# Where the causal mask of a small-head attention is applied: TensorE on the scores, or GpSimd on the probabilities

## What was changed

Scores of diagonal steps go to the exponential without a mask. After it GpSimd sets the probabilities above the diagonal to zero, for two heads at a time, and the product of that step waits for these selects. The products for the maxima keep their mask. GpSimd's other duties in the causal stage (splitting the maxima, the last product of a block, the power of the norm) are laid between the selects. The constant `neg2t`, its load and its cast are gone.

```diff
@@ -230,9 +230,18 @@
                 n = max(n, na + (nb - na) * (u - a) // (b - a))
         return n
 
+    def max_step(self, pk):
+
+        rows = [u for u, row in enumerate(self.halves) if any(item[0] == "scores" and item[1] == pk for item in row)]
+        return rows[-1] // 2 if rows else -1
+
     def first_col(self, s):
         pk, kt = self.steps[s]
         return P * max(0, kt - TPB * self.packs[pk][0]) if self.causal else 0
+
+    def diagonals(self, s):
+
+        return sum(self.on_diagonal(n) for n in range(s))
 
     def on_diagonal(self, s):
         pk, kt = self.steps[s]
@@ -286,6 +295,7 @@
             sem(n) for n in ("sums_in", "inverse_ready", "inverse_out", "inverse_in"))
         split_step, split_done, shift_in = sem("split_step"), sem("split_done"), [sem(f"shift_in{p}") for p in range(NPACK)]
         s_ready, exp_done, av_done = sem("s_ready"), sem("exp_done"), sem("av_done")
+        cleared = sem("cleared") if causal else None
         od_done, gathered, finished = sem("od_done"), [sem(f"gathered{p}") for p in range(NPACK)], sem("finished")
 
         def probs(e, lo, hi_):
@@ -442,8 +452,17 @@
                     if s + 1 < NOP:
                         rotate(s + 1)
                     split_low(s)
-                pool.wait_ge(consts_set, 3)
-                for pk in range(NPK):
+                def clear_above(s):
+
+                    c = plan.first_col(s)
+                    heads_of = cs[:, s % 2, :].rearrange("p (j q) -> p j q", q=BLK)
+                    for i in range(2):
+                        block_ = heads_of[:, 2 * i:2 * i + 2, c:c + P]
+                        pool.wait_ge(exp_done, HPP * s + 2 * (i + 1))
+                        pool.affine_select(out=block_, in_=block_, compare_op=ALU.is_ge, fill=0.0, base=0,
+                                           pattern=[[0, 2], [1, P]], channel_multiplier=-1).then_inc(cleared, 1)
+
+                def split_maxima(pk):
                     u = pk % 2
                     pool.wait_ge(mx_ready, pk + 1)
                     if pk >= 2:
@@ -456,19 +475,43 @@
                     pool.wait_ge(split_step, 3 * pk + 3)
                     pool.tensor_tensor(mterm[:, u, :, :, 2], mrest[:, :, :], mterm[:, u, :, :, 1],
                                        ALU.subtract).then_inc(split_done, 1)
-                    pool.wait_ge(split_done, pk + 1)
-                    if pk == NPK - 1:
+
+                def finish(k):
+                    for p in range(NPACK):
+                        pool.wait_ge(gathered[p], 16 * 2 * HPP * (k + 1))
+                    pool.wait_ge(inverse_in, 16 * HEADS * (k + 1))
+                    pool.tensor_tensor(OT[:, q_cols(order[k], 0, BLK)], num[:, 0, :], rden[:, :], ALU.mult).then_inc(finished, 1)
+
+                pool.wait_ge(consts_set, 3)
+                if causal:
+                    for pk in range(NPK):
+                        if plan.max_step(pk) < 0:
+                            split_maxima(pk)
+                    for s in range(NS):
+                        if plan.on_diagonal(s):
+                            clear_above(s)
+                        for pk in range(NPK):
+                            if plan.max_step(pk) == s:
+                                split_maxima(pk)
+                        for k in range(NB - 1):
+                            if s == min(plan.first[NPACK * (k + 1)] + FINISH + 3, NS - 1):
+                                finish(k)
                         for n in front.early:
-                            front.power(pool, n)
-                    if pk == 2 and tokens:
-                        pool.wait_ge(tokens_in, 16)
-                        front.add_bias(pool)
-                    for k in range(NB - 1):
-                        if pk == (NPK - 1 if causal and k == NB - 2 else NPACK * (k + 1) + 1):
-                            for p in range(NPACK):
-                                pool.wait_ge(gathered[p], 16 * 2 * HPP * (k + 1))
-                            pool.wait_ge(inverse_in, 16 * HEADS * (k + 1))
-                            pool.tensor_tensor(OT[:, q_cols(order[k], 0, BLK)], num[:, 0, :], rden[:, :], ALU.mult).then_inc(finished, 1)
+                            if s == (plan.last_max + front.WHEN["turn"][n]) // 2 - 2:
+                                front.power(pool, n)
+                else:
+                    for pk in range(NPK):
+                        split_maxima(pk)
+                        if pk == NPK - 1:
+                            pool.wait_ge(split_done, NPK)
+                            for n in front.early:
+                                front.power(pool, n)
+                        if pk == 2:
+                            pool.wait_ge(tokens_in, 16)
+                            front.add_bias(pool)
+                        for k in range(NB - 1):
+                            if pk == NPACK * (k + 1) + 1:
+                                finish(k)
                 for n in front.early:
                     front.keep_early(pool, n)
                 front.scatter(pool, 0)
@@ -520,19 +563,18 @@
                             if t == TERMS - 1 and i % 2:
                                 mm.then_inc(place_ready, 1)
 
-                def mask(banks, cols, neg, ready, each):
+                def mask(slot, cols):
 
                     for m in range(2):
                         for half in range(2):
                             rows = slice(HALF * half, HALF * (half + 1))
-                            mm = pe.matmul(ps[:, banks[half], cols], core.ident2[rows, m, :], neg[rows, m, :],
+                            mm = pe.matmul(ps[:, 2 * slot + half, cols], core.ident2[rows, m, :], core.neg2[rows, m, :],
                                            start=False, stop=(m == 1), skip_group_check=True)
-                            if m == 1 and (each or half == 1):
-                                mm.then_inc(ready, 1)
+                    mm.then_inc(max_ready, 1)
 
                 def turn(pk, bank):
                     if opening and pk == 0:
-                        pe.wait_ge(opening.cast, 4)
+                        pe.wait_ge(opening.cast, 3)
                     pe.wait_ge(split_done, pk + 1)
                     for qt in range(TPB):
                         mm = pe.matmul(ps[0:TR, bank, qt * P:(qt + 1) * P],
@@ -560,7 +602,7 @@
                                        KS[rows, 2 * p + i, c * BLK:c * BLK + width], start=True, stop=not diagonal,
                                        skip_group_check=True)
                     if diagonal:
-                        mask((2 * slot, 2 * slot + 1), slice(width - P, width), core.neg2, max_ready, False)
+                        mask(slot, slice(width - P, width))
                     else:
                         mm.then_inc(max_ready, 1)
 
@@ -568,21 +610,15 @@
                     pk, kt = plan.steps[s]
                     qb, p = plan.packs[pk]
                     c, e0 = plan.first_col(s), HPP * s + 2 * i
-                    diagonal = plan.on_diagonal(s)
                     if kt == 0 and i == 0:
                         wait_shift(pe, pk)
                     for half in range(2):
                         entry = ("exp", e0 + half)
                         wait_bank(pe, entry)
                         rows = slice(HALF * half, HALF * half + ROWS)
-                        mm = pe.matmul(ps[:, plan.bank(entry), c:BLK], KS[rows, 2 * p + i, kt * P:(kt + 1) * P],
-                                       QS[rows, 2 * p + i, q_cols(qb, c, BLK - c)], start=True, stop=not diagonal,
-                                       skip_group_check=True)
-                        if not diagonal:
-                            mm.then_inc(s_ready, 1)
-                    if diagonal:
-                        mask([plan.bank(("exp", e0 + half)) for half in range(2)], slice(c, c + P), core.neg2t,
-                             s_ready, True)
+                        pe.matmul(ps[:, plan.bank(entry), c:BLK], KS[rows, 2 * p + i, kt * P:(kt + 1) * P],
+                                  QS[rows, 2 * p + i, q_cols(qb, c, BLK - c)], start=True, stop=True,
+                                  skip_group_check=True).then_inc(s_ready, 1)
 
                 def product(s, half):
 
@@ -594,7 +630,10 @@
                             pe.wait_ge(bank_zeroed, 1)
                         if kt == 0 and pk:
                             pe.wait_ge(od_done, pk)
-                        pe.wait_ge(exp_done, HPP * (s + 1))
+                        if plan.on_diagonal(s):
+                            pe.wait_ge(cleared, 2 * plan.diagonals(s + 1))
+                        else:
+                            pe.wait_ge(exp_done, HPP * (s + 1))
                     if a >= b:
                         return
                     last = kt == plan.key_tiles(qb) - 1
...
```

(12 more changed lines are left out.)

## The program it belongs to

```python
def _attn(x, ln_w, ln_b, conv_w, attn_w, proj_w, n_head):      # n_head = 16, T = 2048, D = 8
    ...
    q = q * cos + _rotate_half(q) * sin
    k = k * cos + _rotate_half(k) * sin
    scores = jnp.einsum('bqhd,bkhd->bhqk', q, k) / jnp.sqrt(jnp.float32(D))
    causal = jnp.tril(jnp.ones((T, T), dtype=bool))
    scores = jnp.where(causal, scores, jnp.float32(-1e+30))
    p = jax.nn.softmax(scores, axis=-1)
    y = jnp.einsum('bhqk,bkhd->bqhd', p, v).reshape(B, T, C)
    return y @ proj_w
```

## The kernel as it stood

| what | before |
|---|---|
| median of 3 runs | 2047.96 us (2047.48 to 2053.44) |
| the profiled execution's own time | 2048.77 us |
| span of the profiled execution | 2046.9 us |
| busy: PE, DVE, ACT, POOL | 1833.3, 1550.6, 1382.3, 365.9 us |
| 1600 to 1640 us: PE, DVE, ACT, POOL | 39.39, 37.61, 36.82, 0.87 of 40 us |
| 1860 to 1880 us: PE, DVE, ACT, POOL | 18.54, 10.18, 16.82, 0.98 of 20 us |
| ACT exponentials of all stages (L713) | 857.9 us busy, 78.0 us idle before them |

### Its profile

One profiled execution on the slowest core, in us unless ns is written; L12 is line 12 of the kernel. 1 busy time (PEld: TensorE's weight loads), 2 busy tenths in 40 slices (PEclk: granted clock), 3 DMA queues, 4 the chain that ended last, 5 costly groups with the idle time before them and its releaser, 6 DMA issues. The chain is left out here.

```text
span 2046.9 us, 40754 instructions
## 1 busy us (share of the span) xinstructions
PE 1833.3 (90%) x16072; PEld 923.4 (45%) x16072; DVE 1550.6 (76%) x2264; ACT 1382.3 (68%) x2565; POOL 365.9 (18%) x522
## 2 busy tenths in 40 slices
PE   6699999999999798489989999999778999999685
PEld 2122222222223398435667776767512333334385
DVE  5899999999997443446777777877578979776434
ACT  3499999999999643255645656566347898888431
POOL 4201000000002314323432121121330000000213
PEclk8799999999999999879999999999867999999897
DMA  5000000000000378400000000000100000000174
GB/s 170 1 3 3 4 11 4 5 9 4 8 7 7 110 244 294 129 0 1 1 1 1 1 1 1 1 1 1 53 0 2 5 3 12 5 12 6 51 265 160
DMA packets 53021, 81.70 MB, mean 40 GB/s; under 512 B 9216, under 2 KB 37888, under 8 KB 52704
## 3 DMA queue, kind: packets, MB, share of 16 engines
q1 hardware_dynamic: 47664, 70.63, 10.8%
q0 software_dynamic: 3072, 6.30, 1.0%
q10 hardware_dynamic: 2096, 2.17, 0.3%
HBM read 64.26 MB, written 12.06 MB: 37 GB/s over the span
## 5 line engine op out<-in xcount | busy, mean ns | idle before, releaser
L787 DVE TENSOR_REDUCE a_mx<-psum 128x2 f32<-128x1024 f32 (+2 forms) x832 | 907.1, 1154 | 78.9 <-PE psum L559 41.8
L713 ACT ACTIVATE a_cs<-psum 128x512 f32<-128x512 f32 (+3 forms) x1664 | 857.9, 571 | 78.0 <-PE psum L528 33.0
L603 PE MATMUL psum<-a_cs,a_V 128*16 128x256 f32 (+1 forms) x6400 | 498.9, 382 | 12.1 <-ACT a_OD L693 9.1
L559 PE MATMUL psum<-a_KS,a_QS 48*128 48x512 bf16 (+3 forms) x1664 | 325.7, 382 | 32.3 <-DVE a_mx L787 28.8
L578 PE MATMUL psum<-a_QS,a_KS 51*128 51x512 bf16 (+3 forms) x1664 | 337.7, 377 | 5.8 <-ACT a_cs L713 4.4
L2083 PE MATMUL psum<-b_VW,b_ST 128*128 128x129 f32 x2176 | 251.6, 277 | 12.9 <-DVE X L2193 12.9
L2083 PEld LDWEIGHTS psum<-b_VW,b_ST 128*128 128x128 f32 x2176 | 247.6, 193 | 14.7 <-DVE X L2193 14.7
L578 PEld LDWEIGHTS psum<-a_QS,a_KS 51*128 51x128 bf16 x1664 | 88.3, 92 | 353.8 <-ACT a_cs L713 311.3
L2064 PE MATMUL psum<-b_GT,AT 128*128 128x512 f32 (+3 forms) x640 | 242.0, 532 | 1.6 <-ACT b_ST L2119 1.6
L603 PEld LDWEIGHTS psum<-a_cs,a_V 128*16 128x16 f32 x6400 | 106.8, 94 | 229.2 <-issue 118.2
L2168 DVE TENSOR_TENSOR b_M<-b_M,b_ST 128x512 f32<-128x512 f32 (+3 forms) x288 | 174.9, 607 | 41.9 <-ACT b_ST L2119 12.1
(11 more groups left out here) (227 smaller groups left out, 1530.5 us busy)
## 6 DMA issues: line engine op xcount, KB each, us to landing
e_W<-in_l_experts SPq DMA_DIRECT2D x45, 576.0 KB, 5.5
e_W<-in_l_experts SPq DMA_DIRECT2D x21, 768.0 KB, 5.6
yg<-e_yout SPq DMA_DIRECT2D x14, 256.0 KB, 5.3
xg<-zeros SPq DMA_DIRECT2D x2, 1472.0 KB, 9.7
a_cs<-in_rope ACTq DMA_DIRECT2D x4, 512.0 KB, 10.7
a_QS<-a_mrow SPq DMA_DIRECT2D x128, 3.0 KB
a_cs<-in_rope SPq DMA_DIRECT2D x1, 2048.0 KB, 7.7
a_num<-a_OD SPq DMA_DIRECT2D x120, 16.0 KB
```

The source lines that it names most:

```text
L559: mm = pe.matmul(ps[:, 2 * slot + half, 0:width], QS[rows, 2 * p + i, q_cols(qb, qt * P, P)], KS[rows, 2 * p + i, c * BLK:c * BLK + width] ...
L603: mm = pe.matmul(ps[32 * j:32 * j + 2 * HD, AV_BANK, a:b], V[:, kt, HPP * p + j, :], probs(e, a, b), start=(kt == 0 and half == 0), stop=last,
L713: act.activation(probs(HPP * s + j, c, BLK), ps[:, plan.bank(entry), c:BLK], ACT.Exp, scale=scale).then_inc(exp_done, 1)
L787: dve.tensor_reduce(mx[:, pk % 2, qt, 2 * i:2 * i + 2, c], banks, AX.X, ALU.max).then_inc(max_done, 1)
```

## Measured

Run time stayed within half a per cent, up by 0.41%.

The changed kernel took 2059.25 us (median of 26 runs, 2052.32 to 2064.22) beside 2049.93 us for the kernel before in 26 runs of its own (2046.92 to 2058.76). The ratio is 1.0041, 95% interval 1.0032 to 1.0051: slower by 0.4%, 9 us.

A forecast was written before the change was run, and what follows sets the result against it. ScalarE's exponentials, in a short loop with TensorE, were taken to set the causal stage's pace. About 1.5 us per pack, less 0.2, gave 1.3 times 16, a loss of 20 us; the forecast was 2066 us, range 2042 to 2085.

The forecast's parts named there:

- A select of 0.9 us, with handovers 1.1 us: Causal stage, GpSimd: each 128x256 select, two per diagonal step, estimated by size at 0.9 us, with handovers 1.1 us.
- The wait for the select holds TensorE in order, 1.3 us per pack: Diagonal steps: TensorE, waiting at the product, sends next second scores late; about 1.5 us per pack less 0.2, times 16.
- The masks give back at most 14 us: Causal stage: removing 512 transposed mask products saves some 0.11 us per half-step, over 128 half-steps at most 14 us.
- The way to the other side: Causal stage: select takes hardly over 0.5 us and hides, only masks' loss counts, 2036 us; faster by over 0.3%: 0.18.
- GpSimd's moved duties should cost little: GpSimd in the causal stage: moved splits of the maxima and the block's last product should cost little; no figure given.

## Afterwards

### Why the prediction came out on the right side, and where its reasons failed

**What was forecast and what came.** The prediction was 2066 us, slower, within 2042 to 2085, with a chance of 0.70 for slower by over 0.3%. Measured were 2059.25 us, slower by 0.41% (0.32 to 0.51%). Direction and range held. The cause that it gave did not, so that it came out on the right side was luck. Its sum gives 2048 + 20 = 2068 us; no step accounts for the 2 us less in the forecast.

**The main cause.** In GpSimd's queue the selects share their place with the last product of a query block, which waits for a transfer of the inverse sums. Where that product stands ahead of a select, the select waits for the transfer as well, and with it TensorE's product, the next scores and the exponentials: 11.1 us without an exponential near 1908 us, and a smaller one near 1720 us. In the trace the stage falls back by 4.5 us against the kernel before at the first place and by 15 us at the second (a fallen clock, told below, has a share in both), and when the next part of the kernel began, it was 12.9 us behind. With only these block products moved three to five steps later the kernel took 2043.75 us, 15.5 us less than the changed kernel, and 0.31% less than the kernel before (0.16 to 0.45%). With only the last of them moved it took 2050.85 us.

**"A select of 0.9 us, with handovers 1.1 us."** This term was mis-sized, and it carried the sum. The select took 0.41 us. The estimate went by a mean: selects of 128x128 in another stage took 0.53 us in one stretch, 0.57 over all. The tile's own view of these shows 0.288 us at the least, 0.606 at the median and 0.842 at the most, in the same shape. The mean holds something else than size, and the trace of the kernel before shows what. Of the 128 selects of 128x128, 37 began while VectorE was idle, and all took 0.288 to 0.295 us. The other 91 began while VectorE ran an elementwise instruction (a `TENSOR_TENSOR`, in 8 cases a `COPY`) on the same stage's buffers, and every one ended 0.15 to 0.21 us after that instruction did, whatever its own work. One of each, and the instruction that the second sat behind:

```profile
1316.31 0.29 POOL L2005 TENSOR_SCALAR_AFFINE_SELECT b_ST<-b_ST 128x128 f32<-128x128 f32 x1 [21.63 <-ACT b_ST L2119]
...
1375.03 0.69 DVE L2168 TENSOR_TENSOR b_M<-b_M,b_ST 128x512 f32<-128x512 f32 x1 [0.19 <-POOL b_ST L2005]
1375.15 0.73 POOL L2005 TENSOR_SCALAR_AFFINE_SELECT b_ST<-b_ST 128x128 f32<-128x128 f32 x1 [0.15 <-ACT b_ST L2119]
```

So the rows that the estimate scaled up held waits for VectorE inside the instruction's own time. Scaled by size from 0.29 us, the select would have come out at 0.58 us at most. In the causal stage VectorE runs mostly reductions (`TENSOR_REDUCE`) of the maxima out of PSUM; 85 selects began during one, none was held by it (0.407 to 0.418 us), and all 128 hardly spread:

```profile
L462 POOL TENSOR_SCALAR_AFFINE_SELECT a_cs<-a_cs x128: 407/408/447, 1582.5 to 1937.8; 128x256 f32<-128x256 f32 x128
```

**"The wait for the select holds TensorE in order, 1.3 us per pack."** The mechanism is real and the runs show its size. It was that each of three transitions in a pack comes 0.35 to 0.7 us later, less 0.2 us for masks gone. With 0.41 us in place of 0.9, 3 x 0.5 = 1.5 us per pack fall away, and what is left of 1.3 is nothing. The trace agrees: after the first four packs, 16 diagonal steps, the changed kernel stood within 0.11 us of the kernel before. With every select doubled, which makes 0.9 us of it, the time rose from 2043.75 to 2073.47 us, 30 us. In the first four packs, at a clock of 1.00, the lag grew by 1.0 us a pack beside the kernel before, near the 1.3 of the prediction; the rest came where the clock had fallen too (3.0 and 3.4 us in two packs) and in the last two packs. So had a select really taken 0.9 us, the loop would have cost about what was forecast.

**"The masks give back at most 14 us."** The bound came from 0.11 us between the end of a score and its exponential, 128 times. With masks and selects both in place and the block products late, the kernel took 2053.26 us; without the masks, 2043.75. They are worth 9.5 us, within that bound, measured with the selects in place. The selects cost some 6.5 us by the same comparison (2053.26 us less the 2050.10 of the kernel before, and 3.4 us for a wait that this kernel avoids elsewhere). In the trace the exchange itself comes out near even in the wide packs (0 us in the first four) and ahead in the narrow ones (2.3 us from pack 9 to pack 13). Little of that gain is left at the end: with late products the next part of the kernel began 3.63 us ahead of the kernel before, and 3.4 us of that is the wait avoided elsewhere.

**The way to the other side.** The prediction named a rival: a select that takes hardly longer than 0.5 us and hides, so that only the masks count, 2036 us. Its first condition came true (0.41 us). But even with the block products out of the way the kernel took 2043.75 us and not 2036, since the selects gave back some 6.5 of the 9.5 us; they did not hide fully.

**"GpSimd's moved duties should cost little."** This is the step that failed: a term put at next to nothing without a row for it. The duties are short (1.3 us for a block product, 1.0 us for a power), but their waits are not. The kernel before showed them in the same view: its three block products in the causal stage waited 36.5 us for their transfer. Then nothing, or only a split of maxima, stood behind them. The change put 128 selects on the critical loop into that queue, with a block product at steps 72 and 152, both on the diagonal. The Trainium skill says, in "PSUM — Partial Sum Buffer", section "Engine vs sequencer instructions", that GpSimd's queue is strictly first in, first out. The trace agrees, since selects whose inputs were ready by about 1908.3 us started at 1917.10, behind a product that waited until 1914.90.

**Two misses that cancelled.** The predicted loss, 20 us, was made of a loop that costs about zero net; the true one, 12.9 us in the trace at the end of the stage and 9.3 us in the medians, was made in two spots that it passed over. The median lost 9.3 us where 18 were forecast, and a number near the measured one was no proof of the reason.

**What follows the pause.** After the pause of 1.76 us, and within that of 9.64 us, TensorE's granted clock fell to its lower level. From 1900 to 1930 us it was 0.69 in the changed kernel and 0.94 in the one before, and eight products that take 0.62 us took 1.05. How much of the 15 us of the last two packs is clock was not isolated. It isn't only the pause: with the block products late, the last two packs still fell back 6.5 us, with no wait of TensorE longer than 0.7 us before the fall, and the clock at 0.75 from 1885 to 1900 us and 0.50 from 1900 to 1915; and with no selects at all but one product behind the next split, they fell back 3.6 us with 0.51 from 1915 to 1930. In these packs the products for the maxima have run out, and TensorE has less to do: in the kernel before it was busy for 13.72 of 15 us from 1885 to 1900 us, beside 39.39 of 40 us from 1600 to 1640 us. Whether the missing masks bring the fall on earlier stays open.

**Was it the late norm?** Behind the waiting product stood two powers of the next part's norm as well. With these put ahead of it, and the product and the selects left as they were, the kernel took 2059.68 us, as slow as the changed one. In its trace the next part of the kernel began 3.8 us earlier, beside the stage's start, than in the changed kernel. So it was mainly the selects' delay, and the norm's share is at most about 4 us.

**The kernel before had the same fault.** Its second block product waited 18.56 us, and the split of maxima behind it started at 1834.18 us although the maxima were there at 1831.3. With the two exchanged in the kernel before, it took 2047.61 us, a ratio of 0.9984 (0.9973 to 0.9996), and from that pack to the fourteenth the stage ran 3.3 us ahead; the next part of the kernel began 3.2 us ahead. So of the 6.3 us by which the changed kernel with late products beats the kernel before, 2.8 us by the medians has nothing to do with masks or selects. By the traces it is nearly all that was gained inside the stage (3.2 of 3.6 us); where the other 2.7 us of the medians come from stays open.

### What to carry to other kernels

When work on the critical loop is given to an idle engine, read not how busy that engine is but how long it waits, and what for: everything behind a waiting instruction in its queue inherits the wait. Put instructions that wait for transfers as late as their readers allow, behind the steps of the loop, before judging the new division of work. And take a duration from the least and the median of its rows together: where they lie far apart, look for what another engine ran at the same time before the mean is used as a price elsewhere. When lags are read at a point inside a stage, read them at the start of the next stage too: here 3.7 us of the lag were slack.

### What the runs showed of the hardware

- A GpSimd select of 128x128 f32 took 0.288 to 0.295 us when VectorE was idle as it began (37 of them). Begun while VectorE ran a `TENSOR_TENSOR` or a `COPY` (91 of them), it ended 0.15 to 0.21 us after that instruction, so that its own row showed up to 0.842 us. One of 128x256 took 0.407 to 0.447 us, also when it began during a `TENSOR_REDUCE` out of PSUM (85 of them, 0.407 to 0.418 us).
- A pause of TensorE of 1.76 us, with shorter pauses behind it, was followed by 10 us at a granted clock of 0.52 (1724.5 to 1734.5 us), and a group of products of 0.62 us took 1.05 us there. Its own pack fell back 2.4 us and the next one 2.0 us; the clock's share of this was not measured by itself.
- Issuing the 16 transfers of one block's inverse sums took the sync engine's queue 5.60 us (from 1907.56 us), and the last landed at about 1914.9 us. The wait of the block product is mostly this issuing, after an inverse that was ready at 1900.8 us but whose transfer stood in its turn behind the rows of a pack's maxima (issued from 1903.14 to 1905.94 us): a second queue in which one piece of work held up another.
